# A decoder layer in float32: row and column tiles, another place for the softmax normalisation and the K/V projections, and new orders of work

**Trace summary.** The page is one execution under the profiler, slowest core; times in us unless marked ns, Lnnn a source line. Parts: engine busy times, 40 slices in busy tenths (PEclk is TensorE's granted clock), DMA queues, the critical chain, the costliest instruction groups (busy, mean ns, idle before and its releaser), DMA issues.

```text
span 1817.2 us, 36129 instructions
## 1 busy us (share of the span) xinstructions
PE 1666.7 (92%) x12064; PEld 1497.1 (82%) x12064; DVE 1496.2 (82%) x3540; ACT 889.4 (49%) x2351; POOL 774.7 (43%) x809
## 2 busy tenths in 40 slices
PE   3699999999999999999999999999999999999986
PEld 3588888889888888888888988888888888898875
DVE  4778888888888888888888888888888888888652
ACT  2255544455554455555445555444555444555441
POOL 2344444444544444444444454444444444445320
PEclk9899999999999999999999999999999999999887
DMA  4000000000000000000000000000000000000000
GB/s 113 9 9 1 15 15 15 14 14 0 14 14 14 14 14 14 0 14 14 14 14 14 12 2 14 14 14 14 14 0 14 14 14 14 14 10 5 9 7 12
DMA packets 44572, 24.99 MB, mean 14 GB/s; under 512 B 24432, under 2 KB 44528, under 8 KB 44528
## 3 DMA queue, kind: packets, MB, share of 16 engines
q1 hardware_dynamic: 44528, 24.43, 5.1%
HBM read 16.03 MB, written 8.39 MB: 13 GB/s over the span
## 4 chain that ended last, share of the span: by engine, by line
PE 56%; DVE 30%; issue 9%; ACT 4%; DVEq 0%; DMA 0%; SPq 0%; POOL 0%; ACTq 0%; POOLq 0%
PE bank L377 49%; DVE a_conv L809 6%; PE bank L611 4%; DVE x_nmax L942 3%; DVE dve_scrap L252 2%; DVE a_xn L759 2%; PE bank L383 2%; DVE f_xn L759 2%; ACT x_prob L1211 2%; DVE a_E L792 1%; DVE a_stats L746 1%; DVE x_stats L746 1%; DVE f_s L1018 1%; DVE f_th L1013 1%; DVE x_xnT_lo L774 1%
## 5 line engine op out<-in xcount | busy, mean ns | idle before, releaser
L1211 ACT ACTIVATE x_prob<-bank,x_nmax 128x77 f32<-128x77 f32 x1024 | 247.7, 327 | 167.9 <-DVE x_nmax L942 163.7
L377 PEld LDWEIGHTS bank<-x_Vx,x_probT 77*128 77x128 f32 x2048 | 251.6, 193 | 2.9
L377 PE MATMUL bank<-x_Vx,x_probT 77*128 77x17 f32 x2048 | 246.2, 255 | 0.0
L1222 ACT ACTIVATE x_probT<-bank 77x512 f32<-77x512 f32 x256 | 152.4, 595 | 92.0 <-PE bank L611 92.0
L942 DVE TENSOR_REDUCE x_nmax<-bank 128x4 f32<-128x308 f32 x256 | 121.3, 474 | 59.8 <-PE bank L377 58.4
L611 PE MATMUL bank<-ident,x_prob 128*77 128x128 f32 x1024 | 155.9, 275 | 0.4 <-ACT x_probT L1222 0.4
L809 DVE SCALAR_TENSOR_TENSOR a_conv<-a_raw,cw,a_conv 128x256 f32<-128x256 f32 x384 | 156.2, 477 | 0.0
L1306 POOL TENSOR_TENSOR x_rstd<-x_ve,mhalf 128x2 f32<-128x2 f32 x32 | 22.6, 706 | 301.2 <-DVE x_ve L752 301.2
L1330 POOL TENSOR_TENSOR a_Er_lo<-a_E,a_Er_hi 128x512 fp32r<-128x512 f32 x32 | 74.2, 2320 | 142.2 <-ACT a_Er_hi L1114 142.2
L611 PEld LDWEIGHTS bank<-ident,x_prob 128*77 128x77 f32 x1024 | 124.0, 148 | 7.6 <-issue 0.6
L377 PE MATMUL bank<-x_K_bd,x_Q_stack 128*128 128x308 f32 x256 | 98.6, 385 | 15.0 <-ACT x_prob L1211 12.3
(11 more groups left out here) (250 smaller groups left out, 5585.2 us busy)
## 6 DMA issues: line engine op xcount, KB each, us to landing
x<-in_x SPq DMA_DIRECT2D x32, 256.0 KB, 2.9
out<-x SPq DMA_DIRECT2D x32, 256.0 KB, 2.2
ctxT<-in_ctxT SPq DMA_DIRECT2D x32, 77.0 KB, 2.5
keep<-in_mask SPq DMA_DIRECT2D x32, 19.2 KB, 2.6
f_s<-in_fWu SPq DMA_DIRECT2D x2, 256.0 KB, 5.6
a_AT<-in_Wv SPq DMA_DIRECT2D x1, 256.0 KB, 3.8
a_okn<-in_Ws SPq DMA_DIRECT2D x1, 256.0 KB, 3.9
a_qn<-in_Wg SPq DMA_DIRECT2D x1, 256.0 KB, 3.8
```

Of the source, the lines that this page charges most:

```text
L377: return pe.matmul(out, lhsT, rhs, start=start, stop=stop, skip_group_check=True)
L1211: ins = act.activation(prob[:, u % 2, i, :], X0[:, i * S2:(i + 1) * S2], ACT.Exp, scale=-1.0, bias=nmax[:, u % 2, i:i + 1])
L1222: act.activation(probT[:, u % 2].rearrange("p h t -> p (h t)"), X1[0:S2, :], ACT.Copy).then_inc(on.x_pT, 1)
```

**Starting point.**

| | before |
|---|---|
| median time of 3 runs | 1815.75 us |
| profiled execution's own time | 1817.4 us |
| span of its profile | 1817.2 us |
| TensorE matmul busy | 1666.7 us (92%), 12064 instructions |
| TensorE weight loads busy | 1497.1 us (82%) |
| VectorE busy | 1496.2 us (82%), 3540 instructions |
| ScalarE busy | 889.4 us (49%), 2351 instructions |
| GpSimd busy | 774.7 us (43%), 809 instructions |
| moved by DMA | 24.99 MB in 44572 packets |
| the chain that ended last | TensorE 56%, VectorE 30%, "issue" 9%, ScalarE 4% |

**Computes.**

```python
def _chunk_abc(q, k, v, s):
    ...
    z = jax.lax.cumlogsumexp(s, axis=0)
    g = jnp.exp(z_prev - z)
    s_norm = jnp.exp(s - z)
    def step1(hk, inp):
        hk = hk * gi[:, :, None, :] + ki[..., None] * si[:, :, None, :]
        return (hk, jnp.einsum('bhk,bhkm->bhm', qi, hk))
    _, ok = jax.lax.scan(step1, hk0, (q, k, s_norm, g))
    qv = jax.nn.softmax(ok, -1)
    def step2(hv, inp):
        hv = hv * gi[..., None] + si[..., None] * vi[:, :, None, :]
        return (hv, jnp.einsum('bhm,bhmv->bhv', qvi, hv))
    ...
# cross attention: 16 heads of 16, 77 keys
    Q = (queries @ W_q.T).reshape(b, sq, N_HEADS, D_HEAD).transpose(0, 2, 1, 3)
    K = (keys @ W_k.T).reshape(b, -1, N_HEADS, D_HEAD).transpose(0, 2, 1, 3)
    V = (values @ W_v.T).reshape(b, -1, N_HEADS, D_HEAD).transpose(0, 2, 1, 3)
    scores = jnp.where(mask, jnp.einsum('bhqd,bhkd->bhqk', Q, K) / scale, NEG_INF)
    attention = jax.nn.softmax(scores, axis=-1)
    out = einsum('bhqk,bhkd->bhqd', attention, V) ... @ W_proj.T + b_proj
# experts: all 8 are computed, two are weighted in
    logits = jnp.einsum('bnd,de->bne', x, gate_w)
    ...
x = x + _L0_attn_ref(_layernorm(x), ...)
x = x + _L0_xattn_ref(_layernorm(x), ctx_1024, ctx_1024, mask, ...)
x = x + _L0_ffn_ref(_layernorm(x), ...)
```

**Modification.** The cross attention's K and V are projected once, for five groups of 512 context tokens, written to DRAM, and each batch row's part is loaded from there; V comes as a block-diagonal tile. The probabilities lie at a pitch of 80 columns and are transposed 128 columns at a time, 10 transposes for 128 tokens; attention times V then gives the transposed output at once, in two column tiles of 64. The sum of each softmax row comes with its exp, its reciprocal is spread and transposed, and multiplied in afterwards. Two products of the first attention go as pairs of 64-row tiles. The expert gate's high and low parts share one matmul. The three normalisations, the block-diagonal copy of q, the clip and the mask change engine; dummy instructions ("hold") and many waits go; the loop is written out for every batch row, and the first and the last iterations have orders of their own. The new order of VectorE, ScalarE and GpSimd differs as TensorE's does; TensorE's order within an iteration is shown.

```diff
+PITCH = 80
+NT = NH * PITCH // P
+GROUPS = (range(0, 2), range(2, 5), range(5, 7), range(7, 10))
+VS, VW = 6, 4 * HD
 NU = TC * QU
+CTX, GW = 2560, 512
+NG, GT = CTX // GW, GW // P
...
-        def hold(eng, scrap):
-
-
-            eng.tensor_tensor(scrap[:], mhalf[:, 0:1], mhalf[:, 0:1], ALU.mult)
-
...
-            last = B // 2
-            with eng.Fori(2, last - 1) as half:
-                body(Row(half, 1), Row(half, 0), Row(half - 1, 1), Row(half - 1, 0))
-                body(Row(half + 1, 0), Row(half, 1), Row(half, 0), Row(half - 1, 1))
...
+        def pieces():
+
+            found = []
+            for h in range(NH // 2):
+                s = 0
+                while s < S2:
+                    t, p = divmod(h * PITCH + s, P)
+                    n = min(S2 - s, P - p)
+                    found.append((s, n, h, t if h < NH // 4 else t + 1, p, h % 4 * HD))
+                    s += n
+            return found
+
+        V_PIECES = pieces()
...
+        def iterations(first, body, last):
+
+            first()
+            for i in range(3, B):
+                body(i)
+            last()
...
+            def x_vbd(r):
+                written(r)
+                dst = Vbd[r % 2]
+                src = a["v_tok"][r * S2:(r + 1) * S2, :].rearrange("s (g h e) -> s g h e", g=2, h=NH // 2)
+                for s, n, h, t, p, col in V_PIECES:
+                    sp.dma_start(dst[p:p + n, :, t, col:col + HD], src[s:s + n, :, h, :]).then_inc(vbd_in[r % 2], 16)
+
...
-            def a_A(r, c):
...
-                else:
-                    pe.wait_ge(on.a_ktok, upto(r))
-                mm((A0 if c == 0 else A1)[:, :], qkr[r.parity][:, 1, c * P:(c + 1) * P],
...
+            def a_A(r):
+
+                pe.wait_ge(on.a_qbd, upto(r))
+                pe.wait_ge(on.a_ktok, upto(r))
+                for c in range(TC):
+                    for i in range(2):
+                        rows = slice(i * P // 2, (i + 1) * P // 2)
+                        ins = mm((A0 if i == 0 else A1)[:, c * D:(c + 1) * D], qkr[r % 2][rows, 1, c * P:(c + 1) * P],
+                                 q_bd[r % 2][rows, :, c * P:(c + 1) * P])
+                        if c == TC - 1:
+                            ins.then_inc(on.a_A_ps, 1)
...
-            def a_P(r, c):
-
-                pe.wait_ge(on.a_qnT, upto(r, 3))
-                dst = A1 if c == 0 else A0
-                for f in range(2):
-                    ins = mm(dst[:, f * 2 * P:(f + 1) * 2 * P], ET[r.parity][:, f, c * P:(c + 1) * P],
-                             qn_bd[:, f, :, c * P:(c + 1) * P])
-                ins.then_inc(on.a_P_ps, 1)
+            def a_P(r):
+
+                pe.wait_ge(on.a_qnT, upto(r))
+                for c in range(TC):
+                    for f in range(2):
+                        for i in range(2):
+                            rows = slice(i * P // 2, (i + 1) * P // 2)
+                            ins = mm((A1 if i == 0 else A0)[:, c * D + f * P:c * D + (f + 1) * P],
+                                     ET[r % 2][rows, f, c * P:(c + 1) * P], qnT[rows, f, c * P:(c + 1) * P])
+                            if c == TC - 1 and f == 1:
...
-            def x_k(r):
...
-                for j in range(2):
-                    ins = features(X1[:, j * S2:(j + 1) * S2], lambda k: xwk[:, k, j * P:(j + 1) * P],
-                                   lambda k: c[:, k, :])
-                ins.then_inc(on.x_k_ps, 1)
-
-            def x_v(r):
...
-                for k in range(KC):
-                    ins = mm(X2[0:S2, 0:D], c[:, k, :], xwv[:, k, :], start=(k == 0), stop=(k == KC - 1))
-                ins.then_inc(on.x_v_ps, 1)
+            def g_mm(r, m):
+                n = 8 * r + m
+                if n >= 4 * NG:
+                    return
...
+                    pe.wait_ge(ld_g[1], 16 * KC * (NG - 1))
+                if i < 2:
+                    ins = features(dst[:, :], lambda k: xwk[:, k, i * P:(i + 1) * P], lambda k: ctx_in[g][k])
+                else:
+                    for t in range(2):
+                        at = ((i - 2) * 2 + t) * P
+                        ins = features(dst[:, t * D:(t + 1) * D], lambda k: ctx_in[g][k][:, at:at + P],
+                                       lambda k: xwv[:, k, :])
...
             def x_pt(r, u):
...
-                else:
+                if u > 0:
                     pe.wait_ge(on.x_pT, upto(r, NU, u))
-                for i in range(UH):
-                    ins = pe.transpose(X1[0:S2, i * P:(i + 1) * P], prob[:, u % 2, i, :], ident[:])
+                for i, t in enumerate(GROUPS[u % QU]):
+                    ins = pe.transpose(X1[:, i * P:(i + 1) * P], prob[:, t * P:(t + 1) * P], ident[:])
                 ins.then_inc(on.x_pT_ps, 1)
 
-            def x_av(r, u):
-                c, q = divmod(u, QU)
-                if u == 0:
-                    pe.wait_ge(on.x_v, upto(r))
-                elif q == 0:
-                    pe.wait_ge(on.x_o, upto(r, TC, c))
-                pe.wait_ge(on.x_pT, upto(r, NU, u + 1))
-                for i in range(UH):
-                    h = q * UH + i
-                    ins = mm(X2[:, h * (HD + 1):(h + 1) * (HD + 1)], probT[:, u % 2, i, :], Vx[:, h, :])
+            def x_av(r, g):
+                if g == 0:
+                    pe.wait_ge(vbd_in[r % 2], loaded(r, len(V_PIECES)))
+                pe.wait_ge(on.x_pT, upto(r, NU, QU + 2 * (g + 1)))
+                for j in range(VS // 2):
+                    for i in range(2):
+                        t = g * NT // 2 + 2 * i + j
+                        ins = mm(X2[i * VW:(i + 1) * VW, g * T:(g + 1) * T], Vbd[r % 2][:, g, i * VS // 2 + j, :],
+                                 probT[:, t, :], start=(j == 0), stop=(j == VS // 2 - 1))
                 ins.then_inc(on.x_av_ps, 1)
 
-            def x_ot(r):
-                pe.wait_ge(on.x_o, upto(r, TC))
-                turn(X1, xo).then_inc(on.x_oT_ps, 1)
+            def x_rt(r):
+                pe.wait_ge(on.x_rse, upto(r, TC))
+                pe.wait_ge(on.x_pT, upto(r, NU))
+                for f in range(KC):
+                    for c in range(TC):
+                        ins = pe.transpose(X1[:, f * T + c * P:f * T + (c + 1) * P],
+                                           rse[:, c, f * P:(f + 1) * P], ident[:])
+                ins.then_inc(on.x_rT_ps, 1)
 
...
             def f_gate(r):
...
-                mm_halves(F1[0:NE, 0:T], [
-                    (lambda i, k=k: fgate[i][:, k, :], lambda i, k=k: xnT["f"][i][:, k, :]) for k in range(KC)
-                ]).then_inc(on.f_gate_ps, 1)
+                for k in range(KC):
+                    for i in range(2):
+                        ins = mm(F1[0:2 * NE, 0:T], fgate2[:, k].rearrange("p i e -> p (i e)"), xnT["f"][i][:, k, :],
+                                 start=(k == 0 and i == 0), stop=(k == KC - 1 and i == 1))
+                ins.then_inc(on.f_gate_ps, 1)
 
             def f_lg(r):
 
                 pe.wait_ge(on.f_lgT, upto(r))
                 for c in range(TC):
-                    ins = mm(F1[:, T + c * NE:T + (c + 1) * NE], lgT[:, c * P:(c + 1) * P], ident[0:NE, 0:NE])
+                    ins = pe.transpose(F1[:, T + c * 2 * NE:T + (c + 1) * 2 * NE], lgT[:, c * P:(c + 1) * P],
+                                       ident[0:2 * NE, 0:2 * NE])
                 ins.then_inc(on.f_lg_ps, 1)
 
...
+            def body(i):
+                x_proj(i - 3); a_vtok(i - 1); a_A(i - 1); g_mm(i, 0); x_turn(i - 2); a_state(i - 1)
+                g_mm(i, 1); x_q(i - 2); a_turn(i); f_turn(i - 3); a_ok(i - 1); x_s(i - 2, 0)
+                f_gate(i - 3); a_qk(i); f_u0(i - 3); g_mm(i, 2); x_s(i - 2, 1); f_lg(i - 3); a_v(i)
+                g_mm(i, 3); a_qt(i - 1); x_s(i - 2, 2); f_v0(i - 3); a_s(i); x_s(i - 2, 3)
+                x_pt(i - 2, 0); a_P(i - 1); x_pt(i - 2, 1); x_s(i - 2, 4); x_pt(i - 2, 2); a_o(i - 1)
+                x_s(i - 2, 5); x_pt(i - 2, 3); a_g(i); x_pt(i - 2, 4); f_st(i - 3, 0); x_s(i - 2, 6)
+                f_u1(i - 3); x_pt(i - 2, 5); f_v1(i - 3); x_s(i - 2, 7); x_pt(i - 2, 6); x_av(i - 2, 0)
+                a_c(i); x_pt(i - 2, 7); a_ot(i - 1); f_st(i - 3, 1); x_av(i - 2, 1); x_rt(i - 2)
+                a_wo(i - 1); f_yy(i - 3, 0); f_yy(i - 3, 1); a_et(i); a_ktok(i)
+
...
-            def norm_stats(s, src, r):
-
+            def norm_stats(s, src):
                 for c in range(TC):
-                    dve.bn_stats(ln_stats[s][:, c, :], src[:, c, :]).then_inc(on.stats[s], 1)
-                dve.wait_ge(on.stats[s], upto(r, TC))
-                hold(dve, dve_scrap)
+                    ins = dve.bn_stats(ln_stats[s][:, c, :], src[:, c, :])
+                ins.then_inc(on.stats[s], 1)
...
-            def norm_apply(s, src, r):
-                dve.wait_ge(on.rstd[s], upto(r))
-                if later(r):
-                    dve.wait_ge(on.xnT_ps[s], upto(before(r)))
-                for c in range(TC):
```

(176 more changed lines are left out.)

835 lines of the change are left out of this document (420 added, 415 removed).

**Forecast.** TensorE was taken as the bound: 43.6 us of work plus 2.2 idle per batch row, times 32, is 1466 us; with 50 outside the steady rate and 34 for projections 1550, less some hidden by orders, 1540, range 1460 to 1640.

**After the run.** Run time went down by 18.4%.

The changed kernel takes 1483.05 us (median of 4 runs, 1481.52 to 1485.34) against 1816.47 us for the one before in the same comparison: the ratio is 0.8165, 95% interval 0.8153 to 0.8176, or 333 us less.

The account below looks back on a forecast made before the run.

Parts of the forecast that it names:

- Direction and bound: Whole kernel: TensorE bounds the long middle, busy 201.52 of 212 us, so taking work from it makes it faster, chance 0.95.
- Work saved per batch row: TensorE in the steady loop: 4.9 to 9.2 us less per batch row, 7 taken, leaving 43.6 us of work.
- attention times V: TensorE per batch row: 64 short instructions (6.5 us) become 24 of 256 columns, 5.2 us in sequence or 2.6 side by side.
- the masked products: Two products on TensorE per batch row: they keep their 3.4 us, or halve it if row tiles overlap.
- the K and V projections: TensorE per batch row: these leave the loop, about 1.8 us less.
- 12 transposes less: Probability transposes on TensorE per batch row: from 32 to 20, 1.3 us less.
- gate and logits: Expert gate and logits on TensorE per batch row: 0.5 us less.
- Idle time of TensorE: Steady loop: 2.2 us idle left per batch row, giving 45.8 us per row, with VectorE still behind TensorE.
- What lies outside of the steady rate: Mostly the kernel's start: 111 us before, 50 left through weights split as needed and own orders, plus 34 for projections.
- the batched projections: Kernel start: K and V projected once, some 34 us of dense TensorE work, half of it in gaps.
- the orders of work: New instruction orders may hide some of the projections' time, so 1540 us in place of 1550.
- The way to a slower kernel: V tile gathered per batch row by 12 transfers of 64-byte pieces sets the rate, 1870 us; chance of slower 0.03.

**Why the prediction was right, and which terms were mis-sized.**

**The main cause.** TensorE sets the rate before and after, and the change took 8.9 us of busy time per batch row from it (50.9 to 42.05 us in the steady windows), of a rate that fell from 53.58 to 43.08 us per batch row; 32 x 10.50 = 336 us is the whole gain. The largest part is tiles that run side by side: with the two tiles of attention times V and of the second masked product kept apart by other matmuls in 29 of the 32 iterations, and the same instructions otherwise, the kernel took 1619.5 us in place of 1483.05. So the overlap gives up to 136 of the 333 us, and at least the 99 us that the distances between starts account for. Two more parts were tried alone: matmuls like the K and V projections put back into each batch row cost 47 us, the dummy VectorE instructions put back 29. If such parts add up, these are 175 to 212 us; the rest is read from the traces below and wasn't tried alone.

**Direction and bound: right.** The prediction said that TensorE bounds the kernel and that work taken from it is time gained. Putting 1.81 us of matmuls back into each batch row, on TensorE alone, cost 47 us of the 58 added. It isn't always so much: with the column tiles' matmuls of attention times V ordered one tile behind the other, 31 us were added to TensorE and 15 showed, and its idle time took up the rest.

**Time: 1540 us forecast, 1483 measured, inside of 1460 to 1640.** Three terms were off.

- *Work saved per batch row, 7 us taken, 8.9 measured.* This is the largest miss. The prediction added up terms to 4.9 to 9.2 us, the span being whether tiles overlap, and took the middle. They overlap in full: pairs of matmuls start 7 ns apart. Summed over both traces as distances between starts, less idle time, attention times V gives 3.8 us per batch row (6.7 to 2.9; 1.3 or 3.9 had been put), the masked products 1.05 (3.25 to 2.2; nothing or 1.7), the K and V projections 1.75 (1.8), 12 transposes less 0.8 (1.3), gate and logits 0.5 (0.5). These are 7.9. The other 1.0 us lies in products that did not change but follow each other more closely. A part of that is VectorE's relief: TensorE's busy time differs by 0.3 us per batch row with and without the dummy instructions in the kernel before, and by 0.4 in the kernel after. 1.9 us x 32 = 61 us.
- *Idle time of TensorE, 2.2 us per batch row left, 1.0 measured (2.6 before).* The prediction had VectorE fall from 46 to 38 us (46.6 to 37.0 measured) and stay behind TensorE, and gave next to nothing for it. But it gives something although VectorE isn't the bound: the kernel before without its six dummy instructions per batch row (VectorE's busy time 67 us less) is 30 us faster, and when they were put back into the kernel after (37 us more) they cost 29 us. In idle time of TensorE alone this is 0.5 us per batch row in the kernel before and 0.6 in the kernel after, 15 to 19 of the about 50 us that went; the rest (normalisations on ScalarE, orders of work) was not tried apart. 1.2 us x 32 = 38 us.
- *What lies outside of the steady rate, 84 us allowed (50, and 34 for the batched projections), 101 measured, and 103 before.* TensorE does work 26.39 of the first 40 us where it worked 14.43, and starts at 10.3 us and not at 16.5, but the projections of all context tokens are new there: 80 instructions with 256 columns and 40 with 512, 34 us by the distances between starts, as forecast (it had also said that half would fall into gaps, and counted all). What was saved beside them is about as much, and not the 61 us (111 to 50) that the prediction allowed from no row. It had read 111 and not 103 us for the kernel before, from 53.3 us per batch row in place of 53.58. 17 us the other way.

These three are -61 - 38 + 17 = -82 us. The steady work before had been put at 50.6 us per batch row and was 50.9, which gives 11 back: -71 us, and that leads from the prediction's sum of 1550 to the span of 1479.7. The 10 us that it took off in advance for the orders of work went the right way, from no row. That the time fell within 4% is in part luck: terms that were 99 us too dear met others that were 28 us too cheap.

**The way to a slower kernel did not come up.** It was that the V tile, gathered in 12 transfers of 64-byte pieces per batch row, would set the rate. DMA share in the steady state is 0.09 to 0.10, and no wait for that load appears among TensorE's waits.

**Not foreseen:** the exp that gives its sum is followed by an accumulator read of 205 ns, 210 us of ScalarE in all. ScalarE is then at 31.6 of 43.08 us per batch row and stays behind TensorE, but its part of the chain that ended last rose from 4% to 16%. What the reads cost was not tried.

**What of the change gave nothing.** About 20 waits per batch row, implied by the order of the other engines, put back on TensorE: 1483.94 us against 1483.05, no difference beyond the intervals. The loop written out in the kernel before: ratio 1.0001 (0.9986 to 1.0017).

The Trainium skill, page "TensorEngine Tiling (Array Packing)", section "Tiling Modes", says that different tiles can load weights and multiply in parallel, and its "Theoretical Speedup" gives up to 2 times for one dimension of 64. This case's trace agrees: twelve instructions of two tiles took the 1.44 us that six of one tile took.

**What to carry to other kernels.**

Where TensorE is the bound, look for products that leave half of the array's rows or columns unused, price them by the distance between starts, and put the two halves side by side: here two tiles took the time of one, and that is lost when work on the whole array stands between them. What TensorE's time is worth lies between half and about all of it: 31 us added gave 15, 58 gave 47, some 126 gave 136. If the condition of such a term ("if they overlap") can't be read from the trace, it is worth more as two separate cases than as a mean. And an engine that is busy 87% of the time beside the bound still costs: of 67 us taken from it 30 came back as time, of 37 us added 29, so count that in. About 20 waits per batch row that the order implied, and the loop written out, changed nothing that could be measured here.

**What the runs showed of the hardware.**

- Two tiles overlap without being neighbours. With six instructions of one column tile ahead of six of the other, the starts form two series at a step of 0.215 us, the second beginning 0.488 us after the first, before the first's fourth start at 0.698; for row tiles with four ahead of four nothing was lost, with eight ahead of eight a half (1.64 us against 1.09 side by side and 2.18 apart). For the eight ahead of eight the trace names the tile, since each tile's last matmul raises a semaphore: the first tile's is eighth in the order of the program and eleventh by start, in all 32 batch rows. The Trainium skill, page "TensorE: Matmul & The Clock Gate", section "The mechanism", says that matmuls start and end strictly in the order of the program. The starts recorded here differ from that, and the measurement decides.
- A product of one column on VectorE (both inputs in SBUF) took 434 ns in the mean and 149 to 1069 ns in the kernel before. It takes long beside two of GpSimd's operations on 128x512: 132 of the 192 took 149 to 161 ns, and the other 60 took 1022 to 1069 and ended within 30 ns of one of these two. The dummy that starts at 1005.69 us ends with GpSimd's subtraction, and the next with its addition; another at 1027.57 us, beside GpSimd's power, took 0.15 us. GpSimd and VectorE of the kernel before, in two timelines:

```profile
1005.66 1.04 POOL L1355 TENSOR_TENSOR a_okn<-a_okn,a_okmax 128x512 f32<-128x512 f32 x1 [5.09 <-DVE a_okmax L860]
1006.66 1.28 POOL L1388 TENSOR_TENSOR x<-x,xbias 128x512 f32<-128x512 f32 x1
```

```profile
1005.69 1.02 DVE L252 TENSOR_TENSOR dve_scrap<-mhalf 128x1 f32<-128x1 f32 x1
1006.64 0.23 DVE L982 MAX8 f_top<-f_logit 128x8 f32<-128x8 f32 x2
1006.90 1.05 DVE L252 TENSOR_TENSOR dve_scrap<-mhalf 128x1 f32<-128x1 f32 x1
1007.87 0.08 DVE L986 MATCH_VALUE_LOAD f_topi<-f_top,f_logit 128x8 f32 x1
```

  The change also turned the square of the softmax sums from a tensor_tensor into a scalar_tensor_tensor of the same size: 734 ns in the mean before, 156 after. That this is the same wait is argued from these rows and wasn't tried apart.
- ScalarE's exp of 77 columns took 326 ns with and 327 without the sum; the sum's cost is the separate read of 205 ns.
